# Rows of frequencies and norms asked for ahead of x, and a first group whose weights are multiplied chunk by chunk with warming products between, in a kernel of four residual layers

## The chip, the cores and the metric

One Trainium2 chip, eight cores, one launch. Each core computes one of the eight rows of the batch and nothing passes between cores. The metric is the device time in microseconds of the slowest core.

## What is computed

For each of the eight rows of the batch, x is 128 tokens by 512 numbers, float32. Four layers are added to it in turn:

```
x = x + dense(x)      # x W + bias + scale * (x A[i]) B[i], rank 16, i picked by the row's adapter number
x = x + attention1(x) # q, k, v from x; RMS norm and rotation of q and k; 512 cached keys and values
                      # through a table of pages, 128 new ones; 32 query heads over 8 key heads; Wo
x = x + dense2(x)     # x W + 0.5 * (x A[j]) B, rank 32
x = x + attention3(x) # q, k, v, o each with a rank-16 adapter; rotation; causal mask; Wo
```

In the first attention, which the change touches:

```
q = rmsnorm(x Wq, q_norm_w);  k = rmsnorm(x Wk, k_norm_w)
freqs = pos * inv_freq;  rotate(t) = [t1 cos - t2 sin, t2 cos + t1 sin]     # pos = cache length + token
scores = rotate(q) . [cached k, rotate(k)] / sqrt(128);  o = softmax(scores) [cached v, v];  o Wo
```

## The kernel before

Everything of a core's row of the batch stays in SBUF; the weights of all four layers (51 MB in all with the cached keys and values) stream through it. An attention is worked in eight groups of four query heads, one key head and one value head: the group's weights are 512 rows in four chunks of 128, each chunk [128 x 768] (512 columns of queries, 128 of keys, 128 of values). The chunks go into a ring of eight slots, so that two groups' weights are there at once. A matmul of float32 operands is carried out in two passes and shows as two records in the trace.

Order is written out by hand, one instruction stream for each engine, joined by semaphores. Nothing reorders it.

*DMAs at the start.* SyncE (SP) asks for the small table of numbers, the first half of x, the four chunks of the dense layer's weights (`load_in(W0_AT)`, L411) and the bias (L431 to L434); then it waits for the second of these chunks and asks for the four chunks of the first group (`load_in(WQKV1_AT)`, L437). ScalarE (ACT) asks on its own queue for `fixed` (L1118), the second half of x (L1119), the rows of frequencies (L1121, 0.5 KB) and the rows of norms (L1122, 1 KB), in this order. Both rows count on the semaphore `const_in`, both halves of x on `x_in`. GpSimd (POOL) gathers the adapter's rows and, behind the first chunk of dense weights, the first two groups' cached keys and values.

*TensorE up to the first scores.* `keep_warm(n)` issues n transposes of the identity into a bank that nobody reads; they do no work of the computation (in the trace `po<-ident`, L478). The stream is: 10 warming products; wait for `const_in`; a product of the row of ones with the rows of frequencies and norms, which spreads them over the 128 partitions (L915, `pq<-vectors,low`); 6 warming products; wait for `x_in`; the transposes of x (`tp<-ident,x`); 10 warming products; `dense0()`: four chunks of the dense weights (`sc<-w_in_st,xT_f`), the low-rank product (`tp<-xT_f,a`) and the adapter's and bias' product, 4 warming products, the transposes of the new x, 5 warming products; then `attention(A1, True)`.

*The first group.* `project_kv(0)` multiplies the four chunks for keys and values (`weigh_whole`, L507, bank `tp`), `project_q0(0)` the four chunks for the first two query heads (bank `pq`), `project_q0(1, ...)` those for the other two heads, in pieces. Between them come the transposes of the cached keys (`flip_cached`), of the group's own rotated key (`flip_k0`, `sc<-ident,roped` x1) and of the first rotated query half (`flip_q0(0)`, `sc<-ident,roped` x2). Before `project_q0(0)` TensorE waits for `norms_made`, which VectorE (DVE) signals once it has taken the spread rows out of the bank `pq` (`norm_weights`, L1270). `project_kv(0)` waits for `t_f`, the copies of the transposed x in SBUF.

*Behind the first group.* ACT copies keys and values out of their bank (`take_kv`), then the first query half (`take_q0(0)`), both L939 (`qkv`). DVE works `rope_k0` and then `rope_q0(0)`, and POOL `rope0`: the keys' rotation (L1577), the root of their mean square (L1586), the scaling of the rotated key (L1590, `k_roped`), and then the queries' part of the rotation (L1577), for which `rope_q0` waits before its sum (L1346).

The lines of the first group and of the start on TensorE:

```
if cached:
    project_kv(0)
    pe.wait_ge(norms_made, 1)
    project_q0(0)
    project_q0(1, [0])
    flip_cached(0)
    flip_k0()
    project_q0(1, [1])
    flip_q0(0)
```

Of the kernel before, what the change touches and what calls it, by code (L numbers as in the profile page):

```python
# [28 lines left out]
B, S, DM = 8, 128, 512  # L29
P = 128  # L30
CH = DM // P
# [3 lines left out]
QW = HG * HD  # L35
KVW = 2 * HD
PW = QW + KVW
# [29 lines left out]
W0_AT, WQKV1_AT, W2_AT, WQKV3_AT = 0, 1, 1 + G, 2 + G  # L67
# [110 lines left out]
def build(nc, d, out):  # L178
    with ExitStack() as ctx:
# [13 lines left out]
        x = sb("x", [P, DM])  # L193
# [69 lines left out]
        pkv = tp1[:, 0:KVW]  # L263
# [18 lines left out]
        x_in = sem("x_in")  # L282
# [192 lines left out]
        def _(pe):  # L475
# [5 lines left out]
            def keep_warm(n):  # L481


                transposes([(po[:, 0:P], ident[:])] * n)
# [117 lines left out]
            def attention(A, cached):  # L602
# [10 lines left out]
                def project_kv(g):  # L613
                    n = first_in + g
                    if n < FIRST_SPLIT:
                        if g == 0:

                            pe.wait_ge(t_f, 4)
                        last = weigh_whole(pkv, n, QW, PW, True)
                    else:  # L620
                        last = weigh(pkv, n, QW, PW, cached)
                    if not cached:
                        if g == 0:

                            pe.wait_ge(low3_hi, 5)
                            pe.wait_ge(low3_lo, 2)
                        pe.wait_ge(b3_placed[g % 2], B3_PLACED * (g // 2 + 1))
                        last = nc.tensor.matmul(pkv, low3[:, 1], b3[:, g % 2, QW:PW], start=False, stop=True)
                    last.then_inc(A.kv_done, 1)

                def project_q0(half, chunks=range(CH)):

                    lo = half * QW // 2
                    last = weigh_whole(q0_ps[half], WQKV1_AT, lo, lo + QW // 2, True, chunks=chunks)
                    if CH - 1 in chunks:
                        last.then_inc((A.half_done, A.q_done)[half], 1)
# [244 lines left out]
                        project_out(g - 1, [3])  # L881

                if cached:
                    project_kv(0)

                    pe.wait_ge(norms_made, 1)
                    project_q0(0)
                    project_q0(1, [0])
                    flip_cached(0)
                    flip_k0()  # L890
                    project_q0(1, [1])
                    flip_q0(0)
                    project_q0(1, [2, 3])
                    keep_warm(4)
                else:
                    project_q(0)
                    project_kv(0)
                    keep_warm(6)
                    flip_q(0)
                    flip_k(0)  # L900
                    keep_warm(4)
# [14 lines left out]
            keep_warm(6)  # L916
            pe.wait_ge(x_in, 32)
            flip_x(None)
            keep_warm(10)
            dense0()  # L920
            attention(A1, True)
            dense2()
# [14 lines left out]
        def _(act):  # L937
# [3 lines left out]
            def flip_whole(n):  # L941
                for half in range(2):
                    act.wait_ge(t_done, 2 * n - 1 + half)
                    copy(xT_f[:, 2 * half:2 * half + 2], flipped[half]).then_inc(t_f, 1)
# [171 lines left out]
                copy(o_of(g), o_ps3).then_inc(A3.o_sb, 1)  # L1116

            act.dma_start(fixed[:], d["fixed"]).then_inc(fixed_in, 16)  # L1118
            act.dma_start(x[:, DM // 2:DM], d["x"][:, DM // 2:DM]).then_inc(x_in, 16)  # L1119
            rows_of = lambda lo, hi: vectors[:, lo * HALF:hi * HALF].rearrange("p (t e) -> p t e", e=HALF)  # L1120
            act.dma_start(rows_of(0, 2), d["freqs"]).then_inc(const_in, 16)  # L1121
            act.dma_start(rows_of(2, 6), d["norms"]).then_inc(const_in, 16)  # L1122
            flip_whole(1)
            act.wait_ge(args_made, 1)
            nc.scalar.activation(sines[:].rearrange("p k l e -> p k (l e)"), args, ACT.Sin).then_inc(sines_made, 1)
# [727 lines left out]
```

## Time and profile before

| | us |
|---|---|
| median of 3 runs | 284.53 |
| lowest, highest of the 3 | 282.66, 301.58 |
| the profiled execution, its own time | 282.77 |
| span of its slowest core (core 1) | 281.0 |
| spans of the eight cores | 277.3 to 281.0 |
| TensorE busy in the span of core 1 | 261.6 (93%) |
| VectorE, ScalarE, GpSimd busy | 190.8, 174.7, 165.7 |
| read from HBM | 49.53 MB, 177 GB/s over the span |

The profile is of one execution. A span runs from a core's first to its last instruction; the time of an execution holds a little more than the span of its slowest core. In rows of the chain of waits, three things stand: the start of a piece, its length, what it was. In rows of the timeline a start and a length are followed by engine, line, instruction, what it writes and reads, its shape and the number of records, and in brackets the engine's idle time before it and what ended that. Lengths of neighbouring matmul rows overlap a little there.

### The profile page before, as it was taken

Reading aid. Unit: us, or ns where it says so; the run is one execution under the profiler, and the core shown is the slowest. Engines: PE = TensorE matmul, PEld = TensorE weight load, DVE = VectorE, ACT = ScalarE, POOL = GpSimd, SP = SyncE. Lnnn points to the kernel's source line nnn. Section 1 sums busy time; section 2 is a strip of 40 time slices with the busy share of each in tenths; the row PEclk is TensorE's granted clock in tenths of the full one; section 3 lists DMA queues with packets and bytes.
Section 4 is the critical chain, followed back from the end, with each engine's and each line's share of the span. In section 5 each row is a group of like instructions: output and inputs, shape, how many; then the busy total and the mean of one; then the engine's idle time right before and its main releaser. Section 6 shows DMA issues by size and latency. Waiting matters only on the chain.

```text
span 281.0 us, 4422 instructions; the slowest of 8 cores (277.3 to 281.0 us)
## 1 busy us (share of the span) xinstructions
PE 261.6 (93%) x1443; PEld 210.9 (75%) x1443; DVE 190.8 (68%) x471; ACT 174.7 (62%) x385; POOL 165.7 (59%) x188
## 2 busy tenths in 40 slices
PE   3799997999999999999999999889899999999974
PEld 2547765858879688696896877777788888888762
DVE  1443857677688888878878873788785775776322
ACT  1232583877979778787786566366955856744410
POOL 5502688169598694994949545487285494492100
PEclk9999999999999999999999999999999999999998
DMA  5895699249926818365192770189787798982001
GB/s 69 232 272 172 179 254 364 97 146 286 312 80 130 319 48 250 153 162 174 31 302 79 202 230 7 41 219 378 215 262 217 222 304 247 309 222 82 0 0 38
DMA packets 23869, 51.33 MB, mean 183 GB/s; under 512 B 3843, under 2 KB 4757, under 8 KB 23846
## 3 DMA queue, kind: packets, MB, share of 16 engines
q1 hardware_dynamic: 21938, 45.79, 54.7%
q0 software_dynamic: 1616, 5.11, 5.0%
q10 hardware_dynamic: 292, 0.15, 0.6%
q8 instruction: 11, 0.18, 0.2%
q14 instruction: 12, 0.10, 0.1%
HBM read 49.53 MB, written 0.26 MB: 177 GB/s over the span
## 4 chain that ended last, share of the span: by engine, by line
PE 81%; DVE 8%; ACT 4%; DMA 2%; issue 1%; POOL 1%; ACTq 1%; DVEq 0%; POOLq 0%
PE po L735 13%; PE sc L714 9%; PE tp L478 7%; PE sc L478 5%; PE sc L735 5%; PE pq L522 4%; PE pq L523 4%; PE pq L530 4%; PE pq L366 3%; PE pq L367 3%; PE pq L368 3%; PE sc L720 3%; DMA vectors<-in_norms 2%; PE tp L530 2%; PE tp L523 2%; PE tp L522 2%
## 5 line engine op out<-in xcount | busy, mean ns | idle before, releaser
L353 POOL TENSOR_TENSOR w_in_lo<-w_in_st,w_in_hi 128x768 fp32r<-128x768 f32 (+1 forms) x28 | 54.0, 1941 | 27.1 <-ACT w_in_hi L939 25.1
L1019 ACT ACTIVATE probs<-probs,neg_max 128x640 f32<-128x640 f32 (+1 forms) x64 | 38.8, 608 | 10.5 <-DVE neg_max L1395 5.2
L735 PE MATMUL po<-w_out,oT 128*128 128x512 f32 (+1 forms) x112 | 43.7, 490 | 0.0
L939 ACT ACTIVATE w_in_hi<-w_in_st 128x768 fp32r<-128x768 f32 (+1 forms) x54 | 42.3, 825 | 0.0
L939 ACT ACTIVATE pT_hi<-tp 128x512 fp32r<-128x512 f32 x38 | 21.9, 597 | 23.4 <-PE tp L478 23.2
L353 DVE TENSOR_TENSOR w_in_lo<-w_in_st,w_in_hi 128x768 fp32r<-128x768 f32 (+1 forms) x28 | 33.3, 1198 | 0.2 <-ACT w_in_hi L939 0.2
L1395 DVE CUSTOM_DVE_ANT_0 probs<-sc,mask,rstd 128x640 f32<-128x640 f32 x32 | 27.6, 881 | 6.7 <-PE sc L714 4.8
L1187 DVE TENSOR_TENSOR pT_lo<-tp,pT_hi 128x512 fp32r<-128x512 f32 x38 | 25.4, 686 | 8.9 <-ACT pT_hi L939 8.8
L1577 POOL TENSOR_TENSOR rope_b<-qkv,sin_q 128x256 f32<-128x256 f32 (+1 forms) x16 | 13.2, 843 | 21.6 <-ACT qkv L939 21.5
L478 PEld LDWEIGHTS tp<-ident,probs 128*128 128x128 f32 x152 | 18.3, 141 | 9.2 <-issue 3.7
L735 PEld LDWEIGHTS po<-w_out,oT 128*128 128x128 f32 x112 | 19.1, 190 | 7.2 <-issue 6.2
L478 PE MATMUL tp<-ident,probs 128*128 128x128 f32 x152 | 21.6, 273 | 1.8 <-DVE probs L1467 1.2
L522 PE MATMUL pq<-w_in_hi,xT_hi 128*128 128x512 f32 x52 | 21.1, 405 | 0.0
L523 PE MATMUL pq<-w_in_lo,xT_hi 128*128 128x512 f32 x52 | 20.4, 392 | 0.0
L1547 POOL DMA_INDIRECT kv_st<-in_kv,rows x16 | 16.2, 1011 | 6.4 <-issue 3.5
L1577 POOL TENSOR_TENSOR rope_b<-qkv,sin 128x64 f32<-128x64 f32 (+1 forms) x24 | 13.9, 604 | 6.5 <-ACT qkv L939 6.5
L735 PE MATMUL sc<-w_out,oT 128*128 128x264 f32 x56 | 17.0, 386 | 0.0
L714 PE MATMUL sc<-kT_hi,qT_hi 128*128 128x320 f32 x64 | 15.2, 319 | 0.5 <-DVE qT_lo L1187 0.2
L366 PE MATMUL pq<-pT_hi,v_hi 128*128 128x512 f32 (+1 forms) x35 | 15.6, 444 | 0.0
L714 PE MATMUL sc<-kT_hi,qT_lo 128*128 128x320 f32 x64 | 14.6, 309 | 0.0
L714 PE MATMUL sc<-kT_lo,qT_hi 128*128 128x320 f32 x64 | 14.6, 308 | 0.0
L530 PE MATMUL pq<-w_in_hi,xT_lo 128*128 128x512 f32 x52 | 14.1, 392 | 0.0
(248 smaller groups left out, 666.3 us busy)
## 6 DMA issues: line engine op xcount, KB each, us to landing
w_in_st<-in_wqkv SPq DMA_DIRECT2D x64, 384.0 KB
w_out<-in_wo SPq DMA_DIRECT2D x64, 256.0 KB, 7.5
w_in_st<-in_w SPq DMA_DIRECT2D x8, 256.0 KB
b<-kv_st SPq DMA_DIRECT2D x24, 40.0 KB
b<-kv_st SPq DMA_DIRECT2D x24, 8.0 KB
kv_st<-in_kv,rows POOLq DMA_INDIRECT x16, 8.1
out<-x SPq DMA_DIRECT2D x2, 128.0 KB, 2.0
x<-in_x ACTq DMA_DIRECT2D x1, 128.0 KB
```

The lines of the kernel that those rows point to most:

```text
L353: ops.tensor_tensor(w_in.lo[:, n % 2, c, 0:w], w_in_st[:, slot, 0:w], w_in.hi[:, n % 2, c, 0:w].bitcast(F32), ALU.subtract)\
L478: last = nc.tensor.matmul(o, i, ident[:], start=True, stop=True, is_transpose=True)
L522: nc.tensor.matmul(bank, xT.hi[:, c], w.hi, start=(c == 0), stop=False)
L523: nc.tensor.matmul(bank, xT.hi[:, c], w.lo, start=False, stop=False)
L530: last = nc.tensor.matmul(bank, xT.lo[:, c], w_in.hi[:, n % 2, c, lo:hi], start=False, stop=stop and c == CH - 1)
L714: last = nc.tensor.matmul(sc[h % 2][:, 512 * t:512 * t + KH], ql, kr[:, t * KH:(t + 1) * KH], start=(i == 0), stop=(i == 2))
L735: last = nc.tensor.matmul(bank, o_of(g)[:, h * HD:(h + 1) * HD], w_out[:, m % OUT_GROUPS, h, lo:hi], start=(g == 0 and h == 0), stop=(g == ...
L939: return nc.scalar.activation(o, i, ACT.Copy, **kw)
L1019: nc.scalar.activation(p, p, ACT.Exp, bias=neg_max[:, h:h + 1], scale=-1.0, accum_out=denom[:, h:h + 1]).then_inc(A.exp_done, 1)
L1187: vec.tensor_tensor(dst.lo, src, dst.hi.bitcast(F32), ALU.subtract).then_inc(lo_sem, 1)
L1395: vec.tensor_tensor_reduce(out=halves(probs[:, h, :]), in0=halves(sc[h % 2][:])[:, :, 0:KH], in1=halves(mask1[:]), scale=rstd[:, g % 2, h: ...
L1577: return gp.tensor_tensor(dst[:, :, lo:hi], src[:, :, HALF - lo:HALF - lo + HALF], sin[:, :, lo:hi].to_broadcast([P, n, HALF]), ALU.mult)
```

## The change

Three edits. ACT asks for the rows of frequencies and norms before its half of x. TensorE puts 14 warming products in the place of 10 between the transposes of x and the dense layer. In the first group the keys' and values' matmul and the first query half's matmul of each chunk stand next to each other, and behind the first three chunks 8, 6 and 4 warming products are issued; the waits for `t_f` and `norms_made` both stand ahead of the group. `weigh_whole` with `chunks=[c]` waits only for chunk c, and sets start and stop of the accumulation by the chunk's number, so both banks add up as before.

```diff
                 def project_kv(g):
                     n = first_in + g
                     if n < FIRST_SPLIT:
-                        if g == 0:
-
-                            pe.wait_ge(t_f, 4)
                         last = weigh_whole(pkv, n, QW, PW, True)
...
                 if cached:
-                    project_kv(0)
-
+                    pe.wait_ge(t_f, 4)
                     pe.wait_ge(norms_made, 1)
-                    project_q0(0)
+                    for c in range(CH):
+                        last = weigh_whole(pkv, WQKV1_AT, QW, PW, True, chunks=[c])
+                        if c == CH - 1:
+                            last.then_inc(A.kv_done, 1)
+                        project_q0(0, [c])
+                        if c < CH - 1:
+                            keep_warm(8 - 2 * c)
                     project_q0(1, [0])
...
             flip_x(None)
-            keep_warm(10)
+            keep_warm(14)
             dense0()
...
             act.dma_start(fixed[:], d["fixed"]).then_inc(fixed_in, 16)
-            act.dma_start(x[:, DM // 2:DM], d["x"][:, DM // 2:DM]).then_inc(x_in, 16)
             rows_of = lambda lo, hi: vectors[:, lo * HALF:hi * HALF].rearrange("p (t e) -> p t e", e=HALF)
             act.dma_start(rows_of(0, 2), d["freqs"]).then_inc(const_in, 16)
             act.dma_start(rows_of(2, 6), d["norms"]).then_inc(const_in, 16)
+            act.dma_start(x[:, DM // 2:DM], d["x"][:, DM // 2:DM]).then_inc(x_in, 16)
```

The order of TensorE's instructions from the dense layer's end to the first query half's transposes; `po<-ident` are warming products, `tp<-w_in_st` keys and values, `pq<-w_in_st` the first query half. Before:

```order
L478 MATMUL po<-ident 128x128 x5
L507 MATMUL tp<-w_in_st,xT_f 128x256 x4
L507 MATMUL pq<-w_in_st,xT_f 128x256 x4
L507 MATMUL tp<-w_in_st,xT_f 128x256
L478 MATMUL sc<-ident,kv_st 128x128 x4
L478 MATMUL sc<-ident,roped 128x128
```

And in the changed kernel:

```order
L478 MATMUL po<-ident 128x128 x5
L507 MATMUL tp<-w_in_st,xT_f 128x256
L507 MATMUL pq<-w_in_st,xT_f 128x256
L478 MATMUL po<-ident 128x128 x8
L507 MATMUL tp<-w_in_st,xT_f 128x256
L507 MATMUL pq<-w_in_st,xT_f 128x256
L478 MATMUL po<-ident 128x128 x6
L507 MATMUL tp<-w_in_st,xT_f 128x256
L507 MATMUL pq<-w_in_st,xT_f 128x256
L478 MATMUL po<-ident 128x128 x4
L507 MATMUL tp<-w_in_st,xT_f 128x256
L507 MATMUL pq<-w_in_st,xT_f 128x256
```

Three of the four query matmuls moved from behind the last matmul of keys and values to ahead of it, and 18 warming products were added between the chunks; what follows (the second query half's first chunk, the cached keys) is as before.

ScalarE's queue at the very start of the program, before:

```order
L1118 DMA fixed<-in_fixed 128x43
L1119 DMA x<-in_x 128x256
L1121 DMA vectors<-in_freqs 1x128
L1122 DMA vectors<-in_norms 1x256
L939 ACT_TABLE_LOAD
```

And in the changed kernel, whose lines are two further down:

```order
L1120 DMA fixed<-in_fixed 128x43
L1122 DMA vectors<-in_freqs 1x128
L1123 DMA vectors<-in_norms 1x256
L1124 DMA x<-in_x 128x256
L941 ACT_TABLE_LOAD
```

The half of x moved from the second to the fourth place, behind both rows.

## Rows read from the trace of the kernel before

**Rows 1.** Spans and granted TensorE clock of the cores

```profile
core 0: 277.6 us, clock 0.999
core 1: 281.0 us, clock 0.996
...
core 5: 280.5 us, clock 0.999
```

**Rows 2.** Chain of waits of core 1, first 29 us: start, length, what

```profile
1.23 0.45 ACTq L1119
...
1.71 0.60 ACTq L1121
...
2.34 6.54 DMA vectors<-in_norms
...
9.01 1.61 PE pq L915 x2
10.63 1.47 PE po L478 x6
12.10 0.85 PE tp L478 x4
12.95 2.13 PE po L478 x10
...
22.71 0.55 PE po L478 x5
23.25 1.92 PE tp L507 x8
25.18 1.74 PE pq L507 x8
...
28.49 0.44 PE sc L478 x2
```

**Rows 3.** Timeline of TensorE on core 0

```profile
6.16 1.61 PE L915 MATMUL pq<-vectors,low 1*128 1x384 f32 x2 [2.18 <-DMA vectors<-in_norms]
...
21.06 0.70 PE L507 MATMUL tp<-w_in_st,xT_f 128*128 128x256 f32 x2 [0.50 <-DMA w_in_st<-in_wqkv]
...
25.07 0.44 PE L478 MATMUL sc<-ident,roped 128*128 128x128 f32 x2 [0.18 <-DVE roped L1346]
```

**Rows 4.** DMA issues of core 5, first 10 us: KB each, median us to landing

```profile
w_in_st<-in_w SPq DMA_DIRECT2D x4, 256.0 KB, 7.4
...
x<-in_x ACTq DMA_DIRECT2D x1, 128.0 KB, 4.2
...
fixed<-in_fixed ACTq DMA_DIRECT2D x1, 21.5 KB, 2.3
```

**Rows 5.** Timeline of TensorE on core 5

```profile
9.06 1.61 PE L915 MATMUL pq<-vectors,low 1*128 1x384 f32 x2 [5.08 <-DMA vectors<-in_norms]
...
12.79 1.63 PE L478 MATMUL po<-ident 128*128 128x128 f32 x10
...
21.91 1.99 PE L507 MATMUL tp<-w_in_st,xT_f 128*128 128x256 f32 x8
...
27.22 0.44 PE L478 MATMUL sc<-ident,roped 128*128 128x128 f32 x2 [0.18 <-DVE roped L1346]
```

**Rows 6.** DMA issues of core 0, first 10 us

```profile
x<-in_x ACTq DMA_DIRECT2D x1, 128.0 KB, 2.5
```

**Rows 7.** Timeline of core 1, VectorE and GpSimd around the first group

```profile
16.24 0.23 DVE L1270 TENSOR_SCALAR norm_n<-norm_w 128x128 f32<-128x128 f32 x1
...
25.78 0.65 POOL L1577 TENSOR_TENSOR rope_b<-qkv,sin_k 128x64 f32<-128x64 f32 x2 [12.04 <-ACT qkv L939]
...
27.05 0.40 POOL L1590 TENSOR_TENSOR roped<-roped,rstd 128x128 f32<-128x128 f32 x1
...
27.41 0.46 POOL L1577 TENSOR_TENSOR rope_b<-qkv,sin_q 128x128 f32<-128x128 f32 x1
```

**Rows 8.** Timeline of SyncE on core 1

```profile
1.70 1.87 SPq L411 DMA_DIRECT2D w_in_st<-in_w  x4
```

## The prediction, made before the changed kernel was run

> **What bounds the kernel now.** I read the cores' spans first, then the chain of waits of the slowest core up to the first scores, then the same stretch on faster cores. The eight spans lie between 277.3 and 281.0, 3.7 us apart; rows 1 has three of them. The reader is to see where that comes from. On core 1 the first rotated query half is transposed at 28.49 and the span ends at 281.0, which is 252.5 us later [rows 1, 2]; on core 0 it is transposed at 25.07 and the span ends at 277.6, again 252.5 us later [rows 1, 3]. So what a core loses in its first 28 us it carries to the end, unchanged, and a microsecond won there is a microsecond won in all. On core 5 the remainder is 253.3 (27.22 to 280.5) [rows 1, 5]; I use both figures.
>
> Within the first 28 us the slow cores wait for one thing: the rows of norms, a 1 KB transfer, issued at 2.34, that takes 6.54 us, and TensorE, whose first ten warming products end at 3.98, stands until 9.01 on core 1 [rows 2]. Core 0 has them at 6.16 (idle 2.18 before) [rows 3]. From there core 1 works without a gap to 26.92: six warming products, the transposes of x (12.10), ten more warming products, the dense layer, and the first group's weights from 23.25 [rows 2]. The weights of that group bound only the fast cores: core 0 waits 0.50 us, until 21.06, for the last chunk [rows 3]. Core 1 starts the group at 23.25 and never waits for it.
>
> **The change, part by part.** I follow core 1, with F the start of x's transposes (12.10 now), S the start of the first group (23.25) and K the end of its keys and values (25.18).
>
> *Order of the DMAs.* ACT issues each in 0.4 to 0.6 us: x's half at 1.23 (0.45), freqs at 1.71 (0.60) [rows 2]. Now freqs goes at 1.23 and norms at about 1.23 + 0.60 + 0.04 = 1.87, only 0.47 us earlier than 2.34. What it gains beyond that is a guess between two ends: 2.3 us after its issue like the small table issued first [rows 4], so at 4.2; or 6.54 us, as now [rows 2], so at 8.4. The nearest row is the transfer that has this place in the queue now, x's half: 4.2 us on core 5 [rows 4], 2.5 on core 0 [rows 6]. That gives 4.4 to 6.1, and I take 5.3. The Trainium skill (DMA: Bandwidth & Descriptors, section "Queues, rings and completion order") says that a DMA engine takes turns between the queues that have work for it, a packet from each. The trace goes against an even turn: on core 5 x's half has landed at 1.24 + 4.2 = 5.4, so the norms have ACT's queue to themselves, and TensorE still gets them only at 9.06, with the 1 MB of the dense layer's weights on SP's queue [rows 4, 5]. By the rule x's half, now issued at 2.14, would again need some 4.2 us and land at 6.3; by the row it needs up to the 6.54 us of the norms and lands at 8.7. I take 8.5, since it now stands where the norms stood.
>
> *F.* The norms at 5.3 let TensorE through at 5.4; product with the ones (1.61) and six warming products (1.47) [rows 2] end at 8.5. x is there at 8.5. So F is 8.6, a gain of 3.5 us on core 1 and of less on cores that did not wait: core 0 reaches the product with the norms at 6.16, so F there is about 9.2, and it gains 0.6 [rows 3].
>
> *S.* From F to S core 1 takes 23.25 - 12.10 = 11.15 us. The four products added to the ten cost 4 x 0.110 (five in 0.55) to 4 x 0.213 (ten in 2.13) [rows 2], by whether TensorE's clock is up; the two sets of durations are its levels of 2.4 and 1.2 GHz, and the ten on core 5 took 1.63 us, a part of them at the faster [rows 5]. Nothing covers these four: the first matmul of the dense layer follows them directly. Core 1 is the core with the coldest stretch now; the slowest of eight will be some such core after, too. F to S becomes 11.6, S = 20.2. The weights of the dense layer do not stop it: they are issued from 1.70 to 3.57 [rows 8], the median chunk lands 7.4 us after [rows 4], so the last near 11, and the first matmul on them comes at F + 3 = 11.6, the last some 4 us later.
>
> *The first group.* Now: keys and values 1.92 us, first query half 1.74 [rows 2]. The change deals these eight matmuls (sixteen records) out in pairs with 8 + 6 + 4 = 18 warming products between, 18 x 0.110 = 1.98 us. Would the weights' late landing hide them? The last chunk lands at 21.0 on core 0 [rows 3] (core 1 had it by its use at 24.7 at the latest), and TensorE reaches that chunk at S + 1.92 - 0.44 + 3 x 0.44 + 1.98 = S + 4.8 = 25.0. Nothing hides them. K = S + 1.92 + 1.31 (three of the four query chunks, now ahead of it) + 1.98 = S + 5.2 = 25.4, where it was S + 1.93.
>
> *Behind K.* One would count the query half's earlier end as a gain: it comes 0.44 us after K and no longer 1.74. But behind K stands a row on POOL: the keys' rotation at 25.78, their scale at 27.05, and only then the queries' part at 27.41 (0.46), after which DVE adds and TensorE transposes at 28.49 [rows 2, 7]. It starts from the keys. So the transposes stay at K + 3.3 (28.49 - 25.18), and the earlier half only waits in its bank. TensorE has about 1 us idle there that it did not have. They come at S + 8.5, against S + 5.24 now: this part costs 3.3 us.
>
> *The moved wait for the norms* (behind the keys, now ahead of them) costs nothing: VectorE has made them at 16.47 [rows 7], 7.5 us after the start of the product with the ones; that becomes 12.9, and S is 20.2.
>
> *Sum.* 20.2 + 8.5 = 28.7 against 28.49, +0.2; by the two remainders the span ends at 281.2 or 282.0, say 281.6, +0.6. The profiled execution took 282.77 us, 1.77 above its span of 281.0. 281.6 + 1.8 = 283.4. The median of the three runs shown, 284.53, is 1.8 above the profiled one; that difference is in the range, not in the forecast.
>
> **Rivals.**
> *The start comes early and the clock is up* (faster). Norms at 4.2, x at 6.3: TensorE then sets F, 4.2 + 0.13 + 3.08 = 7.4. F to S 10.4 (core 5's: 21.91, less 12.79 - 0.85 = 11.94 for the start of x's transposes, is 9.97 [rows 2, 5]; with 0.44 for four products more), S = 17.8, K = 23.0, transposes at 26.3, span 278.8 to 279.6, time 280.6 to 281.4. For it: the small table's 2.3 us and core 0's 2.5 for x [rows 4, 6]. Against it: all eight cores must have it. Even then the warming products are not free, as the last chunk is reached at 22.6, behind its landing at 21.
>
> *The norms are as late as now* (slower). The mechanism is the wait that begins at 3.98: if what delays the 1 KB is the weights on the other queue and not x ahead of it, its landing moves by its issue alone, to 1.87 + 6.54 = 8.4. F = 11.6, S = 23.2, transposes at 31.7, span 284.2 to 285.0, time 286.0 to 286.8. For it: core 5's norms, late with x long landed [rows 4, 5]. Against it: their new place is before most of these weights are issued. The point from which it decides is their landing at 5.4: from there each microsecond more adds one, and past 6.3 the result is 1.5 us above the time before.
>
> *TensorE does not stay at its fast clock.* The Trainium skill (TensorE: Matmul & The Clock Gate, section "Part 4: PE-mode transpose") says that transposes do not count as work for the clock; the warming products are transposes. Core 5's ten, which speed up from 0.21 to about 0.11 each with only transposes and one small product before them, go against it [rows 5]. If the clock did fall in the 18, they would take 3.8 us, and the matmuls up to twice as long: +2 to +5 us, time 285 to 288.
>
> *The change does what its order suggests*: weights late, products in their gaps. Then K is 0.5 after the last landing, 21.6, the transposes at 24.9 and the time 279.2 to 280.0. It needs S at 16.5 or before, which even norms at 4.2 do not give.
>
> **Chances.** Forecast (281.3 to 285) 0.55; early start 0.22; norms late 0.13; clock 0.06; weights late 0.04. The range takes in the early start and most of the late norms: 280.6 to 286.4. A measurement of this kernel tells about 2% from no change, 5.7 us; faster by that needs under 277.1 (none of the cases), slower above 288.4 (the worst of the clock's case). So 0.02 faster, 0.94 same, 0.04 slower.
>
> **What would show it.** In the chain of the profile after: the product with the norms at 5 to 6.5 on every core, and a wait for x, not for norms, of up to 2 us before its transposes; the spans of the eight cores closer together than 3.7 us; the 18 products at 0.11 each with no wait for a chunk among them; K to the queries' transposes still 3.3 us, with a gap of about 1 us on TensorE before the keys' transpose; 252.5 to 253.5 us from there to the end. Wrong would be: a wait for chunks of weights in the first group (then the products are free), the norms after 7, or a remainder other than 253.

## The result, and the profile after

| | before | after |
|---|---|---|
| median of 18 runs each, us | 283.32 | 286.21 |
| lowest, highest | 282.19, 301.58 | 284.97, 309.5 |
| the profiled execution, its own time | 282.77 | 286.14 |
| span of its slowest core | 281.0 | 284.4 |

The changed kernel is slower: ratio 1.0088, with an interval of 1.0072 to 1.0104, which is 2.5 us. The forecast was 283.4 us and no change that could be told. The time lies in the range given, but the kernel has moved, and to the slower side. In some executions of the changed kernel, and in nearly all of three experiments below, the cores of a die (cores 0 to 3 or 4 to 7) ran at a lower granted clock; the medians hold these executions, while ratios, and all that is said below of the spans of several executions, leave them out.

The spans of the cores after:

```profile
core 0: 284.2 us, clock 0.995
...
core 3: 284.4 us, clock 0.994
...
core 7: 280.9 us, clock 0.996
```

They are 3.5 us apart, from 280.9 to 284.4, about as wide as the 3.7 of before [rows 1]; over twelve executions of the changed kernel it is 3.1 in the mean. The chain of waits of the slowest core, core 3, up to its first rotated query half (start, length, what):

```profile
1.24 0.60 ACTq L1122
1.84 0.03 issue
1.87 0.23 ACTq L1123
2.10 0.03 issue
2.13 7.53 DMA x<-in_x
...
9.70 1.12 PE tp L478 x4
10.82 2.99 PE po L478 x14
...
21.98 0.63 PE tp L507 x2
22.61 0.43 PE pq L507 x2
23.04 0.87 PE po L478 x8
...
27.21 0.39 ACT qkv L941
...
27.78 0.65 POOL rope_b L1579 x2
...
29.05 0.40 POOL roped L1592
29.45 0.42 POOL rope_b L1579
...
30.45 0.44 PE sc L478 x2
```

The name in the long wait has changed: where the norms stood with 6.54 us [rows 2], now x stands with 7.53. Behind it come fourteen warming products at 0.214 us each (2.99 in all), so on this core none of them sped up, and then, in the group, the eight between the first and second chunk at 0.109. The three edits can be read in three rows: x's wait, `po` x14, `po` x8. From the query half at 30.45 to the end of the span it is 253.95 us; over the eight cores this remainder is 252.2 to 254.0, where it was 252.4 to 253.7.

The timeline of TensorE on the same core (start, length, what, and in brackets what it waited for):

```profile
3.90 1.64 PE L917 MATMUL pq<-vectors,low 1*128 1x384 f32 x2
5.48 1.54 PE L478 MATMUL po<-ident 128*128 128x128 f32 x6
9.70 1.12 PE L478 MATMUL tp<-ident,x 128*128 128x128 f32 x4 [2.68 <-DMA x<-in_x]
...
29.51 0.33 PE L478 MATMUL sc<-ident,roped 128*128 128x128 f32 x1 [1.03 <-POOL roped L1592]
```

The product with the norms follows the warming products at once, at 3.9 on all eight cores: the norms are there by then. What they gave, x took: 2.68 us of idle time before its transposes. The last row shows TensorE waiting 1.03 us for the rotated key. No row between 21 and 31 us ends a wait for weights, on any core.

Four moments of the start carry the comparison: F (x's transposes start), S (the first group starts), the transposes of the first rotated query half, and the span. Mean over eight cores, and in brackets the latest, of one execution each:

| kernel | F | F to S | S | query half transposed | slowest span |
|---|---|---|---|---|---|
| before | 10.3 (11.9) | 10.4 | 20.7 (23.2) | 26.3 (28.5) | 281.0 |
| after | 9.3 (9.8) | 12.0 | 21.3 (22.3) | 29.8 (30.8) | 284.4 |

F came 1.0 us earlier, F to S grew by 1.6, and the stretch from S to the query half went from 5.5 to 8.5. In the mean over the cores the query half comes 3.6 us later and the spans are 3.6 us longer, so the first 31 us account for the loss. These are two single executions; the ratio, from many, puts the loss at 2.5 us.

### The profile page after: what moved, and what is told of

The parts are those of the page before. It is cut to its first block, busy times and chain, and to the rows that moved or that the text cites. A ratio compares the mean times of both kernels' runs of the same rounds, so it can differ in the third digit from the quotient of the medians.

```text
span 284.4 us, 4465 instructions; the slowest of 8 cores (280.9 to 284.4 us)
## 1 busy us (share of the span) xinstructions
PE 265.1 (93%) x1465; PEld 213.4 (75%) x1465; DVE 190.4 (67%) x471; ACT 174.9 (62%) x385; POOL 165.4 (58%) x188
## 4 chain that ended last, share of the span: by engine, by line
PE 77%; DVE 8%; DMA 6%; ACT 3%; POOL 2%; issue 1%; ACTq 0%; DVEq 0%; POOLq 0%
PE po L732 12%; PE sc L711 9%; PE tp L478 6%; PE sc L478 5%; PE sc L732 4%; PE pq L522 4%; PE pq L523 4%; PE pq L530 3%; DMA w_in_st<-in_wqkv 3%; PE pq L507 3%; DMA x<-in_x 3%; PE pq L366 2%; PE pq L368 2%; PE pq L367 2%; PE tp L507 2%; PE po L478 2%
## 5 line engine op out<-in xcount | busy, mean ns | idle before, releaser
L941 ACT ACTIVATE pT_hi<-tp 128x512 fp32r<-128x512 f32 x38 | 21.9, 597 | 23.4 <-PE tp L478 23.3
L1397 DVE CUSTOM_DVE_ANT_0 probs<-sc,mask,rstd 128x640 f32<-128x640 f32 x32 | 27.7, 882 | 6.3 <-PE sc L711 6.3
L478 PEld LDWEIGHTS tp<-ident,probs 128*128 128x128 f32 x152 | 18.3, 141 | 9.2 <-issue 3.7
L478 PE MATMUL tp<-ident,probs 128*128 128x128 f32 x152 | 21.6, 273 | 1.7 <-DVE probs L1469 1.2
L478 PE MATMUL sc<-ident,roped 128*128 128x128 f32 x70 | 11.9, 277 | 2.8 <-POOL roped L1592 1.0
```

Of the source, the lines that this page charges most:

```text
L478: last = nc.tensor.matmul(o, i, ident[:], start=True, stop=True, is_transpose=True)
L941: return nc.scalar.activation(o, i, ACT.Copy, **kw)
L1397: vec.tensor_tensor_reduce(out=halves(probs[:, h, :]), in0=halves(sc[h % 2][:])[:, :, 0:KH], in1=halves(mask1[:]), scale=rstd[:, g % 2, h: ...
```

## The experiments

Ratios are to the kernel before on the same chip. e1 to e4 ran on one chip, e5 to e8, e12 and e13 on a second, e9 to e11 on a third. Only warming products, the place of DMA issues, waits of SP and the order of matmuls differ. Every figure for F, F to S, S and the query half is from one profiled execution.

### The change taken apart

Only the DMAs' order (`e1_order_only`):

```diff
-            act.dma_start(x[:, DM // 2:DM], d["x"][:, DM // 2:DM]).then_inc(x_in, 16)
             act.dma_start(rows_of(0, 2), d["freqs"]).then_inc(const_in, 16)
             act.dma_start(rows_of(2, 6), d["norms"]).then_inc(const_in, 16)
+            act.dma_start(x[:, DM // 2:DM], d["x"][:, DM // 2:DM]).then_inc(x_in, 16)
```

> The kernel before with the one edit on ScalarE's queue (rows of frequencies and norms ahead of its half of x). Theory A (the loss of the change sits in the first group, the order of the DMAs by itself gains): norms there before TensorE asks, x's transposes start near 9.8 on the slowest core against 12.1, ten cold products and the dense layer as before (11.2 to 11.6), group from 21.0 to 21.4, first query half's transposes 5.24 later, so about 2 us under before: ratio 0.993. Theory B (x's later landing and the colder clock behind it eat the gain): ratio 1.000 or above.

Measured: 281.58 us against 282.55, 0.9967 (0.9952 to 0.9983). This lies between the two theories: the interval holds neither A's 0.993 nor B's 1.000. F is 8.7 in the mean (9.0), F to S 11.1. The edit gains 0.9 us in time. In the spans of the two profiled executions it gains 1.9 us (281.0 to 279.1), but an execution's time lies 1.7 to 2.7 us above its slowest span, by execution and not by kernel (1.72 to 2.70 over 28 of the kernel before), so that half a microsecond is not to be read from a pair of spans. The spans of all executions on this chip say what the edit did: the slowest core's fell from 280.45 to 279.5 in the median, and the mean of the eight only from 278.5 to 278.3 (28 executions before, 11 of e1). It helps the late cores and hardly the others.

Only the group: the pairs and the 18 products (`e2_group_only`), with the start as before:

```diff
-                    project_kv(0)
-
+                    pe.wait_ge(t_f, 4)
                     pe.wait_ge(norms_made, 1)
-                    project_q0(0)
+                    for c in range(CH):
+                        last = weigh_whole(pkv, WQKV1_AT, QW, PW, True, chunks=[c])
...
+                        project_q0(0, [c])
+                        if c < CH - 1:
+                            keep_warm(8 - 2 * c)
```

> The kernel before with the first group's edit alone (pairs, 8 + 6 + 4 products). Theory A: 3.3 us above before, ratio 1.0115, the queries' transposes 8.5 us behind the group's start on cores that do not wait for a chunk. Rival (the products lie in the gaps of late weights, at least on the cores that set the end): ratio 1.000 to 1.004.

Measured: 285.61, 1.0102 (1.0079 to 1.0124), +2.9 us, which is theory A. From S to the query half it is 8.53 to 8.54 us on every core, and no core waits for a chunk.

The change without the 18 products, with its pairs (`e3_no_products`):

```diff
-                        if c < CH - 1:
-                            keep_warm(8 - 2 * c)
```

> The changed kernel without the 18 products in the first group; the pairs stay. Theory A: the 1.98 us of the products come back and nothing else, so 284.0 to 284.2, ratio 1.002 against before; the queries' transposes still 3.3 us behind the end of keys and values. Rival (the products keep the clock up): the group's matmuls slow down and the time stays at 286 or rises.

Measured: 283.25, 1.0021 (1.0007 to 1.0035), again theory A. From S to the query half it is 6.56 to 6.58 us on every core, 1.97 under the changed kernel.

The change with the first group as it was, so order and 14 products only (`e4_keys_first`):

```diff
-            keep_warm(10)
+            keep_warm(14)
...
-            act.dma_start(x[:, DM // 2:DM], d["x"][:, DM // 2:DM]).then_inc(x_in, 16)
...
+            act.dma_start(x[:, DM // 2:DM], d["x"][:, DM // 2:DM]).then_inc(x_in, 16)
```

> The changed kernel with the first group as it was before (all four chunks of keys and values, then the query half, no products); DMA order and 14 products stay. Theory A, with the row on GpSimd behind the keys as what sets the queries' transposes: 1.3 us under the version with pairs and without products, 3.3 us under the changed kernel, 282.7, ratio 0.998. Rival (an earlier query half is worth something): not under the version with pairs and without products, 284.1 or more.

Measured: 282.02, 0.9987 (0.9970 to 1.0005), theory A's time. From S to the query half it is 5.31 to 5.42 us, 1.2 under e3.

The four together with the change give a sum, in per cent of the time before and in us (times 2.83):

| edit | from | % | us | predicted, us |
|---|---|---|---|---|
| DMA order | e1 | -0.33 | -0.9 | -3.5 |
| ten products to fourteen | e4 - e1 | +0.20 | +0.6 | +0.45 |
| pairs in the group | e3 - e4 | +0.34 | +1.0 | +1.3 |
| 18 products between | after - e3 | +0.67 | +1.9 | +2.0 |
| sum | after | +0.88 | +2.5 | +0.2 |

Each difference is uncertain by about 0.2 in per cent, 0.6 us, so the four products' share is hardly resolved; but no margin brings the first row near 3.5.

The traces give the last two rows without that margin, as 1.2 (e3 less e4) and 1.97 us (after less e3) from S to the query half. That the pairs cost by the keys and win nothing by the queries is seen around the group of one core of each. In these rows DVE multiplies the queries (L1342) and then adds the part that POOL has made (L1346). The timeline of core 3 of e3, pairs without products:

```profile
23.25 0.59 PE L507 MATMUL pq<-w_in_st,xT_f 128*128 128x256 f32 x2
...
23.45 0.38 ACT L939 ACTIVATE qkv<-tp 128x256 f32<-128x256 f32 x1 [3.38 <-PE tp L507]
...
23.88 0.39 ACT L939 ACTIVATE qkv<-pq 128x256 f32<-128x256 f32 x1
...
25.31 0.28 DVE L1342 TENSOR_TENSOR rope_b<-pq,sin_q 128x128 f32<-128x128 f32 x1
...
25.64 0.46 POOL L1577 TENSOR_TENSOR rope_b<-qkv,sin_q 128x128 f32<-128x128 f32 x1
...
26.20 0.42 DVE L1346 TENSOR_TENSOR roped<-rope_a,rope_b 128x256 f32<-128x256 f32 x1 [0.62 <-POOL rope_b L1577]
...
26.68 0.44 PE L478 MATMUL sc<-ident,roped 128*128 128x128 f32 x2 [0.18 <-DVE roped L1346]
```

And of core 3 of e4, keys first:

```profile
22.72 0.38 ACT L939 ACTIVATE qkv<-tp 128x256 f32<-128x256 f32 x1 [2.08 <-PE tp L507]
...
24.45 0.38 ACT L939 ACTIVATE qkv<-pq 128x256 f32<-128x256 f32 x1 [1.34 <-PE pq L507]
...
24.92 0.46 POOL L1577 TENSOR_TENSOR rope_b<-qkv,sin_q 128x128 f32<-128x128 f32 x1
...
25.21 0.28 DVE L1342 TENSOR_TENSOR rope_b<-pq,sin_q 128x128 f32<-128x128 f32 x1
...
25.52 0.42 DVE L1346 TENSOR_TENSOR roped<-rope_a,rope_b 128x256 f32<-128x256 f32 x1
...
26.00 0.44 PE L478 MATMUL sc<-ident,roped 128*128 128x128 f32 x2 [0.18 <-DVE roped L1346]
```

In e3 the queries are copied 0.43 us behind the keys, in e4 1.73 us behind them. In both, the query half is transposed 3.2 to 3.3 us after the copy of the keys began (26.68 - 23.45, 26.00 - 22.72). In e3 the copied queries lie for 1.4 us before POOL takes them, and DVE stands 0.62 us until POOL is through: the row on POOL that starts from the keys sets the end. In e4 it does not. There POOL is through at 25.38 and DVE ends its own multiplication at 25.49, so the queries' own copy sets the end, by 0.1 us; the chain of waits runs that way on every core of e4 and of the kernel before, and through POOL on every core of e3. With the keys first the two paths end almost together. Moving the queries ahead shortened one and moving the keys back lengthened the other.

### What holds x back

Two theories were put against each other. W: the 1 MB of the dense layer's weights, issued on SP's queue while ACT still issues its small transfers, delays whatever small transfer ACT issues last. Q: the last place in ACT's own queue is slow in itself. In `e5_x_on_sp`, which has the order of e1, SP issues x's second half too, ahead of the weights:

```diff
+            sp.dma_start(x[:, DM // 2:DM], d["x"][:, DM // 2:DM]).then_inc(x_in, 16)
             load_in(W0_AT)
...
-            act.dma_start(x[:, DM // 2:DM], d["x"][:, DM // 2:DM]).then_inc(x_in, 16)
```

> The order-only version, with x's second half moved to SyncE's queue, right behind the first half and ahead of the dense layer's weights. Theory W (what delays a small transfer in the first 9 us is the weights issued before it): x lands by 5.5 and the rows by 3.9, so x's transposes start at 7.0 on every core against 8.0 to 9.0, the group at 17 to 18.5, and the last chunk of its weights (21 to 22 in the profile before) becomes the bound: queries' transposes at 24.8 to 26.0, span 278 to 279.5, about 1 us under the order-only version, ratio 0.993. Theory Q (ScalarE's or SyncE's queue itself is slow for x's 128 rows, whatever is ahead): x lands at 8 or later, time as order-only.

Measured: 281.16 against 282.63, 0.9950 (0.9927 to 0.9972). F is 6.8 on six of eight cores and 8.1 at the latest, and no core waits for x, as W has it; S is 18.0 in the mean. But TensorE now waits for the first group's weights, 1.3 us in the mean and 3.2 us on core 0, and of the gain in F (1.6 us on e1) 0.5 us is left in time, which the two intervals do not tell from nothing. What happened on core 0, the slowest, the timeline of TensorE tells:

```profile
19.77 0.70 PE L508 MATMUL tp<-w_in_st,xT_f 128*128 128x256 f32 x2 [1.73 <-DMA w_in_st<-in_wqkv]
21.97 0.90 PE L508 MATMUL tp<-w_in_st,xT_f 128*128 128x256 f32 x2 [1.50 <-DMA w_in_st<-in_wqkv]
22.66 3.41 PE L508 MATMUL pq<-w_in_st,xT_f 128*128 128x256 f32 x8
```

and in stretches of 2 us (busy time of each engine, then the granted clock, the DMA share and GB/s):

```profile
18.00:20.00 2.00, 0.27 (x2) 0.24 (x2) 0.00 (x0) 0.00 (x0) 0.00 (x0) 1.00 0.86 307
20.00:22.00 2.00, 0.50 (x3) 0.10 (x2) 0.00 (x0) 0.00 (x0) 0.00 (x0) 1.00 0.32 128
22.00:24.00 2.00, 2.00 (x6) 1.60 (x7) 0.62 (x3) 0.38 (x1) 0.53 (x2) 0.58 0.09 8
24.00:26.00 2.00, 2.00 (x7) 1.59 (x6) 0.29 (x1) 0.00 (x0) 1.07 (x3) 0.56 0.85 254
```

TensorE was busy for 0.77 us of four (18 to 22), then the granted clock was 0.58 and 0.56, and the query half took 3.41 us, where it takes 1.89 on core 3 of e4 with the clock up. Behind a wait of 3.23 us this row alone came to 1.5 us more.

In `e6_weights_wait` (one execution) x's half is back in its old place on ACT's queue, ahead of the rows, and the weights are held back until the rows are there:

```diff
+            sp.wait_ge(const_in, 32)
             load_in(W0_AT)
```

> The kernel before, with SyncE holding back the dense layer's weights until the rows of frequencies and norms are there; ScalarE's order is as before (x's half ahead of them). Theory W: the norms land before 5.0 on all eight cores, x's transposes start at 8 or before. Theory Q (x's half ahead of them in ScalarE's queue is what delays them): the norms still land at 5.4 to 8.5. The time itself says little, since the dense weights come 2 to 3 us later.

Measured: 281.25 in its one run, span 278.6. TensorE on core 1, the latest of the eight for the norms:

```profile
5.82 1.61 PE L916 MATMUL pq<-vectors,low 1*128 1x384 f32 x2 [1.84 <-DMA vectors<-in_norms]
...
8.70 1.06 PE L479 MATMUL tp<-ident,x 128*128 128x128 f32 x4
```

With the old order of ACT's queue the norms are used at 4.1 to 5.8 on the eight cores, where they came at 5.75 to 9.06 before; only the weights moved. Theory W had asked for less than 5.0 on all eight. Five cores have it, and three have 5.6 to 5.8, inside the 5.4 to 8.5 that Q had named. So the weights' issue accounts for most of the delay (4.8 us in the mean in place of 7.4), and the rest, as the order of e1 brings them at 3.9 to 5.1, may be x's half ahead of them. With F at 6.8 in e5 this speaks for W in the main, not for W alone.

### What keeps the clock down behind x

In e1, as after, the ten or fourteen products behind x are cold, that is at about 0.21 us each, on all cores but one of each kernel. Do they start cold for lack of work before them? `e7_products_ahead` gives the wait more products and the stretch behind it fewer (e1 with 14 and 2 in place of 6 and 10):

```diff
-            keep_warm(6)
+            keep_warm(14)
             pe.wait_ge(x_in, 32)
             flip_x(None)
-            keep_warm(10)
+            keep_warm(2)
```

> The order-only version with 14 products ahead of x's wait and 2 behind, in the place of 6 and 10: the same 16, eight of them moved into the wait for x (7.0 to 9.0). If the products behind x's transposes are pure delay there: x's transposes still start at about 9, the group starts 0.9 to 1.7 us earlier on every core, the last chunk of weights (21 to 22) then binds some cores, and the time is 0.5 to 1.3 us under the order-only version, ratio 0.992 to 0.995 against before. Rival (products behind x's arrival are what raises the clock for the dense layer): the dense layer's six records take 3.9 to 5 us in place of 2.6 to 3.5, and the time is the same or above.

Measured: 281.85, 0.9978 (0.9955 to 1.0002), not better than e1, and not the 0.992 to 0.995 that was expected. Its rival does not explain it either, as the dense layer's first six records take 2.8 to 3.4 us on seven cores (4.2 on one). S moved from 19.8 to 18.2 in the mean, but waits for chunks of 1.1 us took what it won: the query half is transposed at 25.1 in the mean and 26.3 at the latest, as in e1 (25.3, 26.3). `e12_no_idle` keeps the ten and only fills the wait (6 to 14); I: it is the idle time before x's transposes that keeps the clock down; N: it is not.

```diff
-            keep_warm(6)
+            keep_warm(14)
             pe.wait_ge(x_in, 32)
```

> The order-only version with eight warming products added ahead of x's wait (14 in the place of 6), and the ten behind x kept. x lands at 8 to 9, so the eight fill the wait and delay nothing. In the order-only version the start of x's transposes to the start of the second transposes of x takes 9.89 us in the mean of the eight cores, against 9.16 in the kernel before, where TensorE did not stand before them. Theory I (the idle 0.4 to 2 us just before x's transposes is what keeps the clock down behind them): the mean falls to 9.2 or less. Theory N (the clock comes up by its own time from the start of the program's work): stays at 9.7 to 9.9. Time: 0 to 0.7 us under the order-only version.

Measured: 280.85 against 282.37, 0.9954 (0.9935 to 0.9973). The stretch from x's transposes to the transposes of the new x takes 8.6 us in the mean, where it took 9.9 in e1. N asked for 9.7 to 9.9 and is out. TensorE on core 0 of e12:

```profile
5.48 3.12 PE L478 MATMUL po<-ident 128*128 128x128 f32 x14
8.71 0.66 PE L478 MATMUL tp<-ident,x 128*128 128x128 f32 x4
9.20 1.25 PE L478 MATMUL po<-ident 128*128 128x128 f32 x10
...
20.35 0.70 PE L507 MATMUL tp<-w_in_st,xT_f 128*128 128x256 f32 x2 [0.71 <-DMA w_in_st<-in_wqkv]
```

x's transposes took 0.66 and the ten products 1.25 us, where core 3 after took 1.12 for the first and 3.19 for fourteen of the second. Four of the eight cores have the ten in 1.25 us and one in 1.45; on the other three they stay cold or nearly so (core 2: 2.04). That the idle time as such is what keeps the clock down, as I says, is not shown. On six cores of e5 and all eight of e8 TensorE works from 1.6 us on and waits neither for the norms nor for x, and there too the ten take 1.6 to 2.3 us and the stretch 9.7 and 9.8 in the mean, as in e1. Over e8, e12 has eight more products ahead of x, and over e1 it has the wait filled as well. So work ahead is what the rows show to help, and whether the idle time does harm of its own they do not tell. The gain over e1 in time is 0.4 us, inside the uncertainty of both; S came 0.9 us earlier, and the last row shows what stands next: the group's weights.

### The weights of the first group

SP asks for them only when the second dense chunk has landed. `e8_no_gap` is e5 without that wait:

```diff
-            sp.wait_ge(*w_in_done(W0_AT, 1))
             load_in(WQKV1_AT)
```

> The version with x on SyncE's queue, and SyncE no longer waits for the second dense chunk before it asks for the first group's weights. The DMA rate falls to 70 to 110 GB/s between 10 and 12 us in the profile before; theory: that hole closes, the group's last chunk lands 1 to 2 us earlier (19.5 to 20.5), and the time is 0.5 to 1.5 us under the version with the wait. Rival (the memory gives no more in that stretch, or the cached keys and values now come late): same time, or a wait for the gather.

Measured: 278.36 against 282.63, 0.9856 (0.9829 to 0.9883), the fastest of all here, 4.1 us under the kernel before and 2.7 under e5, where 0.5 to 1.5 had been expected. The issue of the group's weights in the timeline of SyncE, core 1 before:

```profile
9.42 1.77 SPq L411 DMA_DIRECT2D w_in_st<-in_wqkv  x4
```

and core 0 of e8, where it starts 5.0 us earlier:

```profile
4.45 3.65 SPq L411 DMA_DIRECT2D w_in_st<-in_wqkv  x4
```

The stretch from 10 to 12 us on core 1 before (the last three numbers: granted clock, DMA share, GB/s):

```profile
10.00:11.00 1.00, 1.00 (x3) 0.44 (x3) 0.26 (x2) 0.00 (x0) 0.76 (x1) 1.00 0.57 106
11.00:12.00 1.00, 1.00 (x7) 1.00 (x6) 0.90 (x6) 0.00 (x0) 0.72 (x2) 1.00 0.65 74
```

and on core 0 of e8:

```profile
10.00:11.00 1.00, 1.00 (x3) 0.34 (x2) 0.93 (x3) 0.00 (x0) 0.71 (x1) 1.00 1.06 413
11.00:12.00 1.00, 1.00 (x4) 0.42 (x3) 0.97 (x5) 0.42 (x1) 0.94 (x1) 1.00 1.10 378
```

For two microseconds the queues moved 74 to 106 GB/s before; now they move 378 to 413. F is 6.8 on every core, seven of eight cores wait for no chunk of the group, the query half is transposed at 23.4 in the mean, 2.9 us earlier than before, and the slowest span is 276.6, 4.4 us less. The eight spans are 2.5 us apart, no longer 3.7.

### Do warming products pay where weights are late?

`e9_no_gap_pairs` and `e10_x_on_sp_pairs` put the change's group, the edit of e2, into e8 and e5:

```diff
-                    project_q0(0)
+                    for c in range(CH):
...
+                            keep_warm(8 - 2 * c)
```

> The version without the hole (x on SyncE's queue, first group's weights asked for at once) with the change's first group on top: pairs and 18 products. The weights are there when TensorE reaches them (last chunk used without a wait on seven of eight cores), so nothing covers the products: queries' transposes 8.5 us behind the group's start in place of 5.24, time 2.8 to 3.3 us above the version it is built on, 281.2 to 281.7.

> The version with x on SyncE's queue, in which TensorE waits 0.6 to 3.2 us for the group's weights on seven of eight cores (and on core 0 the granted clock then falls to 0.56 to 0.58 from 22 to 26 us), with the change's first group on top. If the products earn their place anywhere, it is here. Theory: they keep the granted clock at 1.00 in the first group on all cores, but reach the last chunk 1 to 2 us behind its landing, and the queries' transposes come at 25.4 to 27.1 against 23.5 to 26.1 (27.7 on the core whose clock fell): 0.5 to 1.5 us above the version it is built on. Rival (keeping the clock is worth more than the delay): the same or under it.

`e11_fewer` is e8 with fewer products behind x:

```diff
-            keep_warm(10)
+            keep_warm(4)
             dense0()
```

> The version without the hole, with 4 warming products in the place of 10 between x's transposes and the dense layer. Theory (the products there are delay wherever the dense weights have landed): TensorE waits 0.5 to 1 us for the first dense chunk instead (it lands at 9 to 10), and reaches the group 0 to 0.6 us earlier; time 0 to 0.6 us under the version it is built on. Rival (they raise the clock for the dense layer): its six records take 3.5 us and more, and the time is above it.

None has a ratio. Of e9, cores 0 to 3 of the profile can be read: spans 277.6, 278.7, 279.7 and 277.8, against 275.5, 275.3, 274.9 and 276.2 in e8, +3.0 in the mean, the query half 8.54 us after S and no wait for a chunk, as in e2. Of e10 no core can be read, and nothing follows from it on time. Of e11, cores 4 to 7 can: 276.3, 276.9, 275.4 and 277.1, against 276.6, 275.3, 275.3 and 274.1, +1.1 in the mean over four cores of one execution on another chip, so six fewer products won nothing that can be seen. On three of these four cores a wait of 0.7 to 0.8 us for a dense chunk took their place, and on three a slower dense layer (its first six records took 4.4 to 5.2 us, in e8 2.7 to 3.5).

The last is e5 with pairs and half as many products, 4, 3 and 2 (`e13_x_on_sp_half`):

```diff
-                            keep_warm(8 - 2 * c)
+                            keep_warm(4 - c)
```

> The version with x on SyncE's queue, pairs, and 4 + 3 + 2 = 9 products between the chunks in the place of 18. It costs S + 1.92 + 1.31 + 0.99 = S + 4.2 to the end of keys and values unless a chunk is late; S is 16.9 to 18.6 and the last chunk lands at 19.5 to 22, so the products are at least partly covered. Theory: queries' transposes at 24.8 to 26.1 on all cores and no core with its clock at 0.6 there: the same as the version it is built on to 0.5 us under it in the time of the slowest core. Rival (products cost what they take, covered or not): 1 us above.

Measured: 280.63 against 282.37, 0.9931 (0.9909 to 0.9954); e5 had 0.9950. The difference, 0.5 us, is inside the two intervals. In the two profiles the products do what they are for: the query half is transposed between 25.2 and 26.2 on all cores, where e5 had 23.5 to 27.7, and the clock is 0.996 to 1.000 on every core, where core 0 of e5 had 0.992. The mean is 0.5 us later than in e5 and the latest 1.5 us earlier. The slowest span, 278.8, is 0.6 less. With one execution of each this is a sign and no more.

## Why the prediction was wrong, by its own steps

*The change's first group: right.* S to the query half was put at 8.5 us and is 8.53 to 8.54 on every core. The last of keys and values to the query half, 3.3, stayed 3.3, held by POOL's row; the earlier query half only waited. There was some luck in the equal number. Before the change this stretch was not POOL's: its part was done at 27.87 [rows 7] and DVE's own multiplications, behind the queries' copy, at 27.99, so the two paths were 0.1 us apart. The 18 products took 0.11 each and hid nothing, as the chunks were there. The gap of 1 us before the keys' transpose is 1.03. The group was priced at +3.3 us and measured +2.9 to +3.0.

*The norms: better than predicted, and worth nothing.* They were put at 5.3, with ends of 4.2 and 8.4; they are there by 3.9, before TensorE asks. The rival in which they stay late (6.54 us behind their issue) is out. But behind the norms stood x.

*Where the 2.8 us of the span went.* The sum gave 281.6 for the slowest span, and core 3 has 284.4. Its F is 9.7 in place of 8.6, its F to S 12.2 in place of 11.6, its group 8.5 as predicted, and its remainder 253.95 in place of the 252.9 between the two used: +1.1, +0.6, nothing and +1.05. The remainders were measured as 252.2 to 254.0 where 252.5 to 253.5 was asked; why core 3 has the long one is not shown, and core 0, with 253.5, ends at 284.2 with the later S. The first two are the steps that failed; the third excess is one core's.

*F: the first failure.* x was predicted to land at 8.5, between a landing at 6.3 by its own old duration and 8.7 by the row of the norms. From its issue it took 7.5 to 7.7 us on the two slowest cores, not 6.4, and landed at up to 9.8, a microsecond past the upper end. The size rested on a row of a transfer of 1 KB. What was delayed there was the last thing that ACT issued, and now that is 128 KB, issued while SP issues four chunks of weights. The Trainium skill (DMA: Bandwidth & Descriptors, section "Queues, rings and completion order") says that an engine takes turns, a packet at a time, between the queues that have work. Weighed against 6.3 for x, the runs go with the row and beyond it: 7.53 us with the weights on the other queue; e6, with the weights held back, brought the norms' latest from 9.06 down to 5.82 with the order of ACT's queue unchanged.

*F to S: the second failure.* It was priced at core 1's 11.15 us with four more products at 0.11 to 0.21, 11.6. It is 12.0 in the mean and 12.2 to 12.4 on the two slowest cores. The four cost +0.6 by time, within bounds (four at 0.213 are 0.85). The rest goes with the order edit itself: in e1, with ten products, F to S is 11.1 us in the mean, against 10.4 before and 10.6 in e2, though the code is the same. x's wait now stands directly before this stretch, and behind 2.7 us of idle the four transposes of x and all fourteen products are cold (core 3: 1.12 and 2.99). Before, six warming products stood between the wait for the norms and the transposes. With the wait filled, in e12, F to the transposes of the new x fell by 1.3 us. But F to S is 10.9 and 11.0 in e5 and e8 too, where F is earlier still and nothing stands idle before it. So the term that was taken as fixed, 11.15 from core 1, depends on what TensorE did before F, and whether the idle time or the earlier start made it longer stays open.

So the order edit was priced at -3.5 us (S from 23.25 to 20.2, less the four products), and the timed runs gave -0.9. Of this miss of 2.6 us, core 0 after shows 1.9: F at 9.8 in place of 8.6, and F to S 12.4 in place of 11.6, so S at 22.15 in place of 20.2. The other 0.7 is not in these two terms. I took the gain on one execution's latest core as the gain in an execution's time. The sum started from that execution's slowest span, 281.0, and the median of 28 slowest spans on e1's chip is 280.45; this makes up 0.5 of the 0.7, if that first profile and the executions on e1's chip can be set side by side.

*The clock.* The rival that the clock would not stay up in the 18 products is out: 0.87 us for eight. The Trainium skill (TensorE: Matmul & The Clock Gate, section "Part 4: PE-mode transpose") says that transposes do not count as work for the clock. In e12 eight more transposes of the identity in the idle time, and nothing else, were followed by transposes of x at 0.66 us in place of 1.11 and ten products in 1.25 us on core 0, and on three other cores the ten took 1.25 as well. Warming products and x's transposes alike run in that mode (both at L478). These rows go against the rule, as [rows 5] did.

*The rivals' own ends.* "Early start" needed x at 6.3; e8, with x issued ahead of the weights, shows F at 6.8. "Norms late" gave 286.0 to 286.8, and the profiled execution took 286.14, but not by its terms: F was 9.8 at the latest and not 11.6. Its reason, that the weights on the other queue are what delays the last small transfer, held in the main (e6); the transfer was x. "Weights late" did not come about in the changed kernel; it is what e5, e7 and e12 ran into, with S at 18.0 to 18.9 in the mean.

What stays open: why one execution's cores get x between 7.6 and 9.7 us; why the time of an execution lies 1.7 us above its slowest span in one execution and 2.7 in another; what of TensorE's work before F sets the length of F to S; and whether 18 products pay where weights are late, since e10 gave no reading. Whether the queues delay a transfer by turns or for want of room was not tried either. Shown is only that the last small transfer comes later with the weights issued around it (e6, e5).

## What to carry to other kernels

When a transfer is moved forward, price the one that takes its place at the end of the queue, with its own size, and look for what delays that place: here it was 1 MB on another queue, and issuing the small transfers ahead of it, then removing the wait that left the queues at 74 to 106 GB/s, won 4.1 us where reordering among the small ones won 0.9. A stretch of matmuls is not a fixed price: F to S, with ten products in it, took 9.2 us on the fastest core of e12 and 12.1 on the slowest of e1, and it was shorter where TensorE had more to do ahead of it. In the first group the 18 warming products, with nothing to wait for, cost their full 2 us; eight put inside a wait cost nothing that could be seen. An operand that is ready earlier gains nothing while the engine that must work on it is still at work on another's.

## What the runs showed of the hardware that was not expected

A 128 KB transfer took 2.2 to 2.6 us from issue to landing on SP's queue and 7.5 to 7.7 on ACT's, issued 0.9 us later, in the same kernel (after, cores 0 and 3). The issues of the four dense chunks on SP varied too: 1.87 us on core 1 before [rows 8], and 1.85 to 3.77 us over the cores of the changed kernel, on core 3:

```profile
1.70 3.64 SPq L411 DMA_DIRECT2D w_in_st<-in_w  x4
```

The granted clock of core 3 after, in stretches of 2 us (third number from the end):

```profile
10.00:12.00 2.00, 2.00 (x11) 2.00 (x10) 1.39 (x6) 1.51 (x3) 1.49 (x2) 1.00 0.63 115
12.00:14.00 2.00, 2.00 (x10) 1.94 (x9) 1.00 (x8) 0.96 (x2) 1.38 (x2) 1.00 0.99 289
```

It reads 1.00, while the warming products of that stretch take 0.21 us each, the duration of the 1.2 GHz level; from 22 to 26 us on core 0 of e5 it reads 0.58 and 0.56, with matmuls at about half speed. The column shows the second kind of slow stretch and not the first, so the first is to be read from the duration of equal instructions.
